# Decoder layer on one core: first row maximum at the eleventh cross step in place of the sixth, with the scores and the context transposes behind it shifted, and most self scores in the tail

**Profiler page.** How to read it: one execution, slowest core, us unless ns; L and a number is a source line. 1 busy time by engine, 2 the same in 40 slices (tenths; PEclk the granted TensorE clock), 3 DMA queues, 4 the chain that set the end, 5 groups by cost and what they waited for, 6 DMA issues and landing times. The chain is left out here.

```text
span 2109.6 us, 29443 instructions
## 1 busy us (share of the span) xinstructions
PE 1842.7 (87%) x11426; PEld 1009.5 (48%) x11426; DVE 1134.6 (54%) x2408; ACT 781.5 (37%) x1210; POOL 391.0 (19%) x404
## 2 busy tenths in 40 slices
PE   3779799889989997999789978997899948999997
PEld 2336235533643364346334633462355335867766
DVE  7626764676568655855685568466844631202111
ACT  1034353435334534453445344534443703031130
POOL 1004001500240034003400240033005010303213
PEclk8679999999999999999999999999999968999999
DMA  7506101700170017002600250034000003523322
GB/s 255 58 12 108 16 2 41 122 3 2 41 123 1 2 54 112 1 1 80 85 2 21 80 65 2 21 83 50 2 11 8 2 14 116 129 92 70 90 55 30
DMA packets 101260, 108.70 MB, mean 52 GB/s; under 512 B 9112, under 2 KB 95970, under 8 KB 101129
## 3 DMA queue, kind: packets, MB, share of 16 engines
q1 hardware_dynamic: 87232, 87.07, 20.5%
q0 software_dynamic: 9984, 12.75, 3.4%
q10 hardware_dynamic: 3920, 7.19, 0.9%
HBM read 70.85 MB, written 38.34 MB: 52 GB/s over the span
## 5 line engine op out<-in xcount | busy, mean ns | idle before, releaser
L613 ACT ACTIVATE pr_x<-psum,key_bias,k_inv 128x512 f32<-128x512 f32 x416 | 299.9, 773 | 344.9 <-PE psum L876 344.9
L1152 DVE TENSOR_TENSOR xn_x<-xn_x,pr_x 128x1024 f32<-128x1024 f32 x240 | 292.2, 1218 | 48.2 <-ACT pr_x L613 45.0
L876 PE MATMUL psum<-qT,xk 64*64 64x512 f32 x2176 | 304.9, 633 | 2.0 <-DVE sumT_x L1157 1.6
L887 PE MATMUL psum<-pr_x,xv 64*64 64x512 f32 x2176 | 292.5, 608 | 0.0
L1027 DVE TENSOR_REDUCE nmax<-psum 128x1 f32<-128x512 f32 (+3 forms) x512 | 222.6, 485 | 116.9 <-PE psum L739 115.4
L597 ACT ACTIVATE pr_s<-psum 128x512 f32<-128x512 f32 x320 | 174.4, 609 | 176.4 <-PE psum L739 99.5
L726 PE MATMUL psum<-k_stack,q_stack 96*128 96x512 bf16 (+3 forms) x512 | 128.8, 333 | 91.9 <-DMA k_stack<-parts 60.4
L491 POOL TENSOR_TENSOR inv_r<-var_r,minus_half 128x4 f32<-128x4 f32 x8 | 8.1, 1007 | 917.4 <-DVE var_r L1002 917.4
L1359 PE MATMUL psum<-w,hT 128*128 128x256 f32 x768 | 166.4, 379 | 0.0
L1347 PE MATMUL psum<-xeT,w 128*128 128x384 f32 x512 | 165.8, 486 | 0.0
L1405 DVE TENSOR_TENSOR oe<-psum,b 128x512 f32<-128x512 f32 x24 | 16.6, 692 | 274.6 <-PE psum L1359 274.6
(11 more groups left out here) (224 smaller groups left out, 2481.4 us busy)
## 6 DMA issues: line engine op xcount, KB each, us to landing
w<-in_L_ffn_w SPq DMA_DIRECT2D x16, 1024.0 KB, 9.8
parts<-pr_s SPq DMA_DIRECT2D x48, 256.0 KB, 2.4
q_stack<-parts SPq DMA_DIRECT2D x48, 256.0 KB, 9.1
k_stack<-parts SPq DMA_DIRECT2D x48, 256.0 KB, 20.6
cb<-in_ctx SPq DMA_DIRECT2D x8, 1152.0 KB
xe<-expert_in SPq DMA_DIRECT2D x8, 792.0 KB, 6.3
expert_in<-xn_x ACTq DMA_DIRECT2D x12, 512.0 KB, 8.3
xn_s<-in_x SPq DMA_DIRECT2D x8, 512.0 KB, 4.8
```

Source lines behind the costliest of these rows:

```text
L613: nc.scalar.activation(pr_x[:, (2 * i + hh) % NPX, :], SX(k - 2 + hh), ACT.Exp, bias=bias, scale=k_inv[:, j * XH + h:j * XH + h + 1]).then ...
L876: mm(dst[to:to + XD, :], xk[lo:lo + XD, hp, j * P + to:j * P + to + XD], qT[lo:lo + XD, hp, :], start=True, stop=True, tile_position=(lo, to),
L887: mm(SUMS[rt][to:to + XD, :], xv[lo:lo + XD, j, 2 * hp + hh, :], pr_x[lo:lo + XD, (2 * i + hh) % NPX, :], start=j == 0, stop=j == KT - 1, ...
L1152: V.tensor_tensor(added, both_heads(i - 1) if j == 1 else added, both_heads(i), ALU.add).then_inc(tiles_added.sem, 1)
```

**Timings so far.**

| what | before |
|---|---|
| median of 3 runs | 2106.01 us (2100.42 to 2109.14) |
| the profiled execution | 2111.36 us, span 2109.6 us |
| TensorE matmul busy | 1842.7 us (87%) |
| VectorE busy | 1134.6 us (54%) |
| ScalarE busy | 781.5 us (37%) |
| GpSimd busy | 391.0 us (19%) |
| row-maximum reduction (L1027) | 512, mean 485 ns |
| addition of exponentials (L1152) | 240, mean 1218 ns |
| self exponential (L597) | 320, mean 609 ns |
| cross exponential (L613) | 544 in two groups, mean 773 ns |

**Task.**

```python
x = x + self_attn(layernorm(x))              # B=8, S=512, D=256, 16 heads of 16, causal
x = x + cross_attn(ctx, layernorm(x), mask)  # 1601 context + 512 latent keys, 4 heads of 64, q and k rms-normed
x = x + experts(layernorm(x))                # 8 experts, top 2, capacity 768, hidden 1024

# self_attn
scores = q @ k.T / SCALE;  probs = softmax(where(causal, scores, -1e12));  out = (probs @ v) @ Wm + bm
# cross_attn
kv = concat([ln(ctx) @ Wkv.T, ln(x) @ Wlkv.T]);  out = (softmax(qn @ kn.T) @ v) @ Wo.T + bo
```

**Change tried.** Only the constants of the plan change; the work of each step stays as it is. The first row maximum moves from position 3.5 to 8.0, the context normalising from 20.3 to 21.0, the context's first key product from 27.2 to 30.9, and the first score product from 22.5 to 26.6. Eleven score products instead of sixteen stand beside the cross units, and the tail, which now holds 29 of them, is ordered anew: the context's key products 5, 1 and 6 and the sums of heads move forward in it.

```diff
-CONTEXT, CONTEXT_FIRST = (0.3, 20.3, 27.2), (-9.0, -6.0, -1.0)
-MAX_AT, MAX_PACE = 3.5, 0.4
-SCORES_AT, SCORES_PACE, SUMS_LAG = 22.5, 0.5, 1.05
-IN_CROSS, HEAD_LAG = 16, 1.3
+CONTEXT, CONTEXT_FIRST = (0.3, 21.0, 30.9), (-9.0, -6.0, -1.0)
+MAX_AT, MAX_PACE = 8.0, 0.4
+SCORES_AT, SCORES_PACE, SUMS_LAG = 26.6, 0.5, 1.05
+IN_CROSS, HEAD_LAG = 11, 1.3
...
-TAIL = [*units(16, 16), ("x_sums", 32), *units(17, 17), ("x_sums", 33), *units(18, 18), ("sc_k", 4), *units(19, 19),
-        ("x_head", 1), *units(20, 20), ("s_sums", 1), *units(21, 21), ("x_T",), ("s_head", 1), *units(22, 22), ("x_out",),
-        ("r_stats",), *units(23, 24), ("sc_k", 5), *units(25, 26), ("r_norm",), *units(27, 29), ("sc_k", 3), ("sc_k", 7),
-        ("r_T",), *units(30, 31), ("r_logits",), ("r_best",), ("s_sums", 2), *units(32, 39), ("r_places",),
-        ("s_head", 2), ("r_slots",), ("s_sums", 3), ("sc_k", 1), ("s_head", 3), ("sc_k", 6), ("s_outT",), ("sc_k", 2),
-        ("s_out",)]
+TAIL = [*units(11, 12), ("x_sums", 32), *units(13, 14), ("x_sums", 33), *units(15, 16), ("sc_k", 4), *units(17, 18),
+        ("x_head", 1), *units(19, 19), ("sc_k", 5), ("s_sums", 1), *units(20, 20), ("x_T",), *units(21, 21), ("s_head", 1),
+        *units(22, 22), ("x_out",), ("r_stats",), *units(23, 24), ("sc_k", 1), *units(25, 27), ("r_norm",), ("sc_k", 3),
+        *units(28, 28), ("sc_k", 7), ("r_T",), *units(29, 29), ("s_sums", 2), *units(30, 31), ("r_logits",), ("r_best",),
+        ("s_head", 2), *units(32, 34), ("sc_k", 6), *units(35, 37), ("r_places",), *units(38, 39), ("sc_k", 2), ("s_sums", 3),
+        ("r_slots",), ("s_head", 3), ("s_outT",), ("s_out",)]
```

**Forecast.** TensorE, 87% busy, was taken to set the pace, with eight key-stack waits summing to 60.4 us. From 2106 us, 70 gained and 35 given back made about 2070; expected 2068 us, range 2045 to 2093.

**After the run.** New time over old: 0.9878, so faster.

| what | after |
|---|---|
| median | 2079.71 us (2074.81 to 2082.36), before in the same comparison 2104.85 us |
| ratio to before | 0.9878, 95% interval 0.9849 to 0.9907 |
| the profiled execution | 2081.07 us, span 2079.3 us |
| TensorE matmul busy | 1824.2 us (88%) |
| VectorE, ScalarE busy | 1134.8 us, 786.4 us (before 1134.6 and 781.5) |

The kernel is 25 us faster, 1.2%. The engines do the same work; only TensorE's busy time is 18 us shorter.

The account below looks back on a forecast made before the run.

Parts of the forecast that it names:

- The gain at the wait: At TensorE's key-stack wait: five cross units ahead of it save 7.5 to 8.6 us and 2 us of clock a section.
- The collision on VectorE: Last maxima meet the context's normalising and transposing on VectorE, near 10 us of work; TensorE waits 2 to 3 us.
- The round trip of the maxima: Between the maxima's transpose and the first score stand only two cross units, 3.4 us: 1 to 2 us lost.
- The tail's end: From last sums to output product, the chain loses the key products that filled it: 2 us net.
- its three losses: TensorE's waits at VectorE's collision, the maxima's round trip and the tail's end: 5 us a section, 35 us in all.
- its way to slower: VectorE's 10 us whole, maxima's wait 4.4 us, tail 4 us: 18 against 10, about 2150 us; slower 0.07.

**Why the prediction was right, and where its terms were off.**

The forecast was 2068 us, from 70 us gained and 35 us given back; measured were 2079.7 us. The direction and the mechanism held. Two of its terms were well too small, and they nearly offset each other, so that the number came this close is in part luck.

**The main cause.** Five cross units now stand ahead of the first row maximum and fill the time in which TensorE waited for the key stack. That wait, 60.4 us in the trace of before, has no line in the trace after. With the first maximum alone put back to position 3.5, the wait returned (56.4 us) and the kernel took 2117.8 us, 38 us more than after the change.

**The gain at the wait** was put at 7.5 to 8.6 us of waiting and 2 us of clock a section. The waiting was right (59.5 us in seven woven sections, 8.5 us each). The clock was at least that: with the wait of the kernel before filled by nine useless products, it took 2088.3 us in place of 2105.4, which is 2.4 us for each of seven sections. This part of the gain has nothing to do with useful work done earlier: TensorE's eight products of a cross unit behind 7.8 to 9.3 us of standing still take 1.98 us in place of 1.09, and the granted clock of that stretch is 0.50, the 1.2 GHz level, and 1.00 once the wait is filled. The Trainium skill, "TensorE: Matmul & The Clock Gate", section "HAM oscillation — how this bites in real kernels", describes a loop in which TensorE waits for a DMA ahead of each tile, the clock falls in that wait, and each tile starts at the lower level; the trace agrees, with that 0.50 behind the wait.

**The collision on VectorE** was the step that failed in size. The prediction said that VectorE, already filled by maxima and additions, would make TensorE wait 2 to 3 us a section when the context's normalising and evictions came among the last maxima, and put nothing down for the clock there. With the context's work alone moved behind the last maximum (position 25.0 in place of 21.0) the kernel took 2033.2 us in place of 2079.7: the collision costs 46.5 us, 6.6 us a section. Taken from one woven section's transposed maxima to the next section's, TensorE is then idle 4.3 us less and busy 2.6 us less. For some 1.7 us of the busy time the clock is the reason, by an estimate: in the kernel after the change, behind a row of waits of 0.3 to 1.2 us TensorE ran 3.5 us at a granted clock of 0.52 (1.89 us in place of 1.09 for eight products, and 3.5 us by the 0.48 that was missing is 1.7), and with the context's work moved away that stretch is gone. So the waits were larger than predicted, and the clock came on top. Nearly two thirds of the gain went back here: without the collision the kernel is 72 us faster than before the change, with it 25.

**The round trip of the maxima** through DRAM, put at 1 to 2 us a section for having only two cross units in it, cost 0.5 us: 8.1 us in five waits, of which 4.6 are the first section's, where before it was 4.4. With the context's work moved away only the first section's wait is left (4.7 us), so the two units cover the round trip.

**The tail's end**, put at 2 us a section, was probably too dear as well, though the times alone don't settle it. Its chain does wait now, 0.98, 1.23 and 0.94 us ahead of the head's transposes, the output transposes and the output product, and the output product then takes 5.41 us in place of 3.62 at a granted clock of 0.52 (761.85 to 764.5 us):

```profile
757.96 0.63 PE L811 MATMUL psum<-ident,sumT_s 128*128 128x128 f32 x4 [0.98 <-DVE sumT_s L1090]
759.82 1.09 PE L667 MATMUL psum<-ident,at_s 128*128 128x128 f32 x8 [1.23 <-DVE at_s L1036]
761.85 5.41 PE L687 MATMUL psum<-w_Wm,xnT_s 128*128 128x256 f32 x16 [0.94 <-DVE xnT_s L1019]
```

The lower clock is not new there. In the tail of before it fell on other products (granted 0.50 from 557 to 559 us), with 32 of the self sums at 3.37 us in place of 2.36:

```profile
557.86 3.37 PE L802 MATMUL psum<-pr_s,v_self 128*32 128x512 f32 x32
```

And with the old order of the tail the kernel took 2073.5 us, 6 us less with overlapping intervals, and a woven section only 0.4 us less. The first section, which has no cross units and which the prediction left out, ends its output product at 165.6 us, where the trace of before has 162.0; with the old tail it is 165.3, so the tail's order doesn't explain that, and its cause stays open.

**The sum** reads: 72 us gained, tail and round trip included, where the prediction had 70 less about 25 for those two (1.5 and 2 us in seven sections); and 46.5 us given back at the collision, where it had about 17 (2.5 us in seven). A gain that was 27 us too small stood against a loss that was 29 us too small, and the prediction's rounding of its three losses to 5 us a section, 35 us, was the last few microseconds of its miss. The prediction's own sums are loose by as much: 2106 less 70 plus 35 is 2071, not 2068, and its way to slower, 18 us against 10 in seven sections, makes 2162 us, not 2150. Why the old tail's shorter waits hardly show in a section's time (2.0 us less idle, 1.6 us more busy) wasn't followed up.

**What to carry to other kernels.**

A long wait of TensorE can be worth more than its length. Here products behind waits of some 8.5 us ran slower, 2.4 us a section: price both, and look for independent work to put ahead of the wait. When work is moved to fill it, look at what its tail end now overlaps: an engine that walks its list in order and is already full in a stage (here VectorE, by an estimate from its means 6.3 us of work for two cross units, which with their maxima took TensorE 6.1 us, from 663.16 to 669.30 us) took another stage's work there only at a cost of 46.5 us, and putting that work one stage later was worth nearly twice what the change itself brought.

**What was not expected of the hardware.**

The clock can fall without a long wait. In the kernel after, behind four waits of 0.3 to 1.2 us within 8 us, eight products of a cross unit took 1.89 us in place of 1.09 at a granted clock of 0.52; with the context's work moved away, the waits and the low clock there went together. That short waits alone do it isn't shown. In the trace of before, the granted clock was 0.50 from 474.84 to 477.36 us behind sixteen products of one column, four transposes and a single wait of 0.58 us, and it stayed at 1.00 from 488 to 494 us, behind a wait of 1.73 us:

```profile
471.65 1.84 PE L897 MATMUL psum<-ones,xn_x 128*128 128x1 f32 x16
...
474.84 0.61 PE L726 MATMUL psum<-k_stack,q_stack 96*128 96x384 bf16 x2 [0.58 <-DVE sent L1164]
...
475.60 1.98 PE L876 MATMUL psum<-qT,xk 64*64 64x512 f32 x8
...
488.52 0.63 PE L837 MATMUL psum<-ident,cb 128*128 128x128 f32 x4 [1.73 <-DVE cT L1113]
489.08 1.09 PE L876 MATMUL psum<-qT,xk 64*64 64x512 f32 x8
```

And useless work can pay: 8 us of throwaway products a section, ahead of a wait that was there anyway and with nothing else changed, made the kernel 17 us faster (0.9914, 0.988 to 0.9948).
